# Graph kernel on one Trainium2 core: step counts and running counts of the sort kept in PSUM

## Chip, cores, metric

The kernel runs on one core of a Trainium2 chip. The metric is the device time of one execution in microseconds. The engines are named as in the profile: PE is TensorE (matmuls), PEld its weight loads, DVE is VectorE, ACT is ScalarE, POOL is GpSimd, SP is SyncE. SBUF is the on-chip memory of all engines, PSUM the smaller one (banks of 512 float32 per partition) that PE writes to.

## The reference

`src` names a node for each of 103,125 edges (100,000 random ones and a loop for each of 3,125 nodes), in no order; each edge has 32 features. What is computed, cut to what matters:

```python
row = src                                  # (103125,)
seg_sum = segment_sum(edge_attr, row, 3125)
seg_max = segment_max(edge_attr, row, 3125)
cnt     = segment_sum(ones, row, 3125)
seg_mean = seg_sum / maximum(cnt, 1)
seg_max = where(cnt > 0, seg_max, 0)
h = concatenate([seg_sum, seg_max, seg_mean, u[0]], axis=1)     # 97 columns
h = relu(h @ W1 + b1) @ W2 + b2                                 # 128, then 64
out = layernorm(x + h)                                          # (3125, 64)
```

## The kernel before

The kernel sorts the edges by node itself and then scans the sorted rows. Edges are laid out 128 to a tile, 806 tiles; 8 tiles make a batch, and there are 100 batches and a short last one of 6 tiles. The batches are cut into three parts (16, 64 and 20 batches and the rest). Each part is a counting sort of its own into a DRAM tensor `sorted_s`, followed by scans of the sorted rows along each partition (a running sum and a running maximum that start anew at each node), a carry between partitions, and a gather of the row at each node's end. At the end the three parts are joined for each node and go through the two matrix products and the normalisation.

A node number is split into a high digit (95 values, `HI`) and a low digit (33 values, `LO`). For each tile DVE makes one-hot rows `hot` of both digits (lines 849 and 853). For a batch b the work of placing its edges is:

- PE, `turn_batch` (line 658): one matmul per tile, high digits against low digits, counts how many edges of the tile each of the 95 x 33 nodes has: the "steps", in the PSUM bank `steps_p`, [95, 33 x 8], with the tile as the fastest index. Then 8 transposes of `hot` go to `hot_tp`.
- ACT, `copy_batch` (line 520): it copies the steps to the SBUF tile `steps` [95, 33 x 9], leaving slot 0 of each group of 9 free (line 525), and then the transposes to `hot_t` (line 530).
- DVE, `place_batch` (line 871): line 876 copies the last slot of the running counts of the batch before into slot 0 of the steps. Line 879 is a scan over the 297 slots (state times mask plus step, where the mask `keep_p`, kept in PSUM, is 0 at slot 0 and 1 elsewhere) and gives the running counts `runs` in SBUF. Line 883 casts them to bf16 (`part1`), line 885 subtracts the cast from them and writes the remainder as bf16 (`part2`).
- PE, `match_tiles` and `entry_tiles` (lines 681 and 692): matches within a tile, and a lookup of both parts by the transposed one-hots; ACT sums the matches to ranks (line 541); DVE picks the entry, adds the rank and writes `place` (lines 891, 894, 899).
- POOL, `scatter_group` (line 456): for each tile an indirect DMA (line 447) that writes 128 rows of 32 floats to their places. POOL issues 806 of them and later 3 for mended rows (line 480) and 75 gathers of nodes (line 489).

The order on each engine is written out by hand in the lists `PLAN` and `POOL_PLAN`. Batches alternate between two halves of the buffers (`par`). `place` is a ring of 10 batches: before DVE overwrites a slot it waits until POOL has retired the batch that used it (line 898), so DVE can be up to some 9 batches ahead of POOL. DVE also does counts ahead (line 860), the heads of the segments (lines 1062 and 1063), and the scans (lines 1111 and 1113). The mask is made once, at line 968; the running counts of a part begin from `starts` (line 984).

Of the kernel before, what the change touches and what calls it, by code (L numbers as in the profile page):

```python
# [27 lines left out]
ALU = mybir.AluOpType  # L28
# [3 lines left out]
P = 128  # L32
# [6 lines left out]
LO = 33  # L39
HI = P - LO  # L40
BT = 8
# [14 lines left out]
SLOT = BT + 1  # L56
# [10 lines left out]
FIRST = [sum(PARTS[:s]) for s in range(NP_ + 1)]  # L67
# [49 lines left out]
def gnn_kernel(nc, x, src, edges, u, w1, b1, w2, b2, out):  # L117
# [8 lines left out]
    with ExitStack() as ctx:  # L126
        def sb(name, shape, dt=F32):
            return ctx.enter_context(nc.sbuf_tensor(name, shape, dt))

        def bank(name, dt=F32):  # L130
            return ctx.enter_context(nc.psum_tensor(name, [P, 512 if dt == F32 else 1024], dt))

        def sem(name):
            return ctx.enter_context(nc.semaphore(name))
# [9 lines left out]
        slot_i = sb("slot_i", [P, LO * SLOT], I32)  # L144
# [18 lines left out]
        ends = sb("ends", [P, LO])  # L163
        starts = sb("starts", [P, NP_, LO])
        ones_lo = sb("ones_lo", [P, LO])
        steps = sb("steps", [P, 2, LO, SLOT])
        runs = sb("runs", [P, 2, LO, SLOT])
        part1 = sb("part1", [P, 2, LO, SLOT], BF16)
        part2 = sb("part2", [P, 2, LO, SLOT], BF16)
        picked = sb("picked", [P, BT, LO])  # L170
# [79 lines left out]
        steps_p = bank("steps_p")  # L250
# [2 lines left out]
        cap_p = bank("cap_p")  # L253
        const_p = bank("const_p")
        ramp_p = const_p[:, 0:HI]
        keep_p = const_p[:, P:P + LO * SLOT]


        made = sem("made")
# [8 lines left out]
        dve_step = sem("dve_step")  # L268
# [10 lines left out]
        hot_ready = sem("hot_ready")  # L279
        step_cnt = sem("step_cnt")  # L280
        hot_tr = sem("hot_tr")
        steps_ready = sem("steps_ready")
        hot_t_ready = sem("hot_t_ready")
        parts_ready = sem("parts_ready")
        match_ready = sem("match_ready")
# [233 lines left out]
        def _(act):  # L519
            def copy_batch(b, par, nt=BT):  # L520

                act.wait_ge(step_cnt, b + 1)
                if not (isinstance(b, int) and b < 2):
                    act.wait_ge(parts_ready, b - 1)
                nc.scalar.copy(steps[0:HI, par, :, 1:1 + nt],  # L525
                               steps_p[0:HI, 0:LO * BT].rearrange("p (l t) -> p l t", t=BT)[:, :, 0:nt]).then_inc(steps_ready, 1)
                act.wait_ge(hot_tr, b + 1)
                if not (isinstance(b, int) and b < 2):
                    act.wait_ge(entry_ready, b - 1)
                nc.scalar.copy(hot_t[:, par, 0:nt, :].rearrange("p a b -> p (a b)"),  # L530
                               hot_tp[:, 0:nt * P]).then_inc(hot_t_ready, 1)
# [35 lines left out]
            for step in PLAN:  # L567
# [31 lines left out]
                elif step[0] == "scan":  # L599
                    s, c = step[1], step[2]  # L600
                    k = FIRST_CHUNK[s] + c
                    a, b = CHUNKS[s][c]
# [15 lines left out]
            for k in range(NB + 3):  # L618
                if 0 <= k - 1 < NB:
                    q = k - 1  # L620
# [6 lines left out]
                if k < NB:  # L627
                    a, b = blocks[k]
# [5 lines left out]
                if 0 <= k - 2 < NB:  # L634
                    a, b = blocks[k - 2]
                    act.wait_ge(y_ready, k - 1)
                    nc.scalar.activation(sq[:, a:b, :], y[:, a:b, :], ACT.Square).then_inc(sq_ready, 1)
                if 0 <= k - 3 < NB:
                    a, b = blocks[k - 3]
# [6 lines left out]
        def _(pe):  # L646
# [11 lines left out]
            def turn_batch(b, par, nt=BT):  # L658

                if not (isinstance(b, int) and b < KEPT):  # L660
                    pe.wait_ge(hot_ready, b - (KEPT - 1))
                if not (isinstance(b, int) and b < 1):
                    pe.wait_ge(steps_ready, b)
                one_hot = hot_of(b, par)
                by_tile = steps_p[0:HI, 0:LO * BT].rearrange("p (l t) -> p l t", t=BT)
                for t in range(nt):
                    ins = nc.tensor.matmul(by_tile[:, :, t], one_hot[:, t, 0:HI], one_hot[:, t, HI:P],  # L667
                                           start=True, stop=True)
                ins.then_inc(step_cnt, 1)
                if not (isinstance(b, int) and b < 1):  # L670
                    pe.wait_ge(hot_t_ready, b)
                for t in range(nt):
                    ins = nc.tensor.transpose(hot_tp[:, t * P:(t + 1) * P], one_hot[:, t, :], ident_b[:, :])  # L673
                ins.then_inc(hot_tr, 1)
# [28 lines left out]
            for step in PLAN:  # L703
# [66 lines left out]
                elif step[0] == "heads":  # L770
# [4 lines left out]
                    for j in range(NODE_J):  # L775
                        if j % RING_J == 0:
                            rings += 1
                            pe.wait_ge(heads_hot, rings)
                        ins = nc.tensor.matmul(misc_p[:, 0:M[s]], head_p[:, j % RING_J, :], head_c[:, j % RING_J, 0:M[s]],
                                               start=j == 0, stop=j == NODE_J - 1)  # L780
                        if j % RING_J == RING_J - 1:
                            ins.then_inc(heads_used, 1)
                elif step[0] == "carry":
# [5 lines left out]
                    for k in range(2):  # L789
                        ins = nc.tensor.matmul(misc_p[0:FR, (k + 1) * P:(k + 2) * P], links[:, k, :], ident_b[:, :],  # L790
                                               start=True, stop=True)
# [18 lines left out]
            for k in range(NB + 2):  # L810
                if k >= 2:
                    q = k - 2
                    a, b = blocks[q]
# [3 lines left out]
                    for j in range(a, b):  # L817
                        ins = nc.tensor.matmul(y_banks[q % 2][0:NODE_P, (j - a) * FN:(j - a + 1) * FN],
                                               ht[:, q % 2, (j - a) * NODE_P:(j - a + 1) * NODE_P], w2_c[:, :],
                                               start=True, stop=True)  # L820
                    ins.then_inc(y_p, 1)
                if 1 <= k <= NB:
                    q = k - 1
# [6 lines left out]
                if k < NB:  # L830
                    a, b = blocks[k]
# [4 lines left out]
                    for j in range(a, b):  # L836
                        ins = nc.tensor.transpose([misc_p, cap_p][k % 2][0:3 * FE, (j - a) * NODE_P:(j - a + 1) * NODE_P],
                                                  feat[0:NODE_P, j, :], ident[0:NODE_P, 0:NODE_P])
# [4 lines left out]
        def _(dve):  # L843
            v = nc.vector
            st = Steps()
# [25 lines left out]
            def place_batch(b, par, slot, n0, nt=BT, nxt=BT, ring_used=True, ahead=()):  # L871


                dve.wait_ge(steps_ready, b + 1)
                dve.wait_ge(dve_step, n0)
                v.tensor_copy(steps[0:HI, par, :, 0], runs[0:HI, 1 - par, :, SLOT - 1]).then_inc(dve_step, 1)
                dve.wait_ge(dve_step, n0 + 1)
                flat = lambda a: a[0:HI, par, :, :].rearrange("p a b -> p (a b)")
                v.tensor_tensor_scan(flat(runs), keep_p[0:HI, :], flat(steps), 0.0, ALU.mult, ALU.add).then_inc(dve_step, 1)  # L879
                dve.wait_ge(dve_step, n0 + 2)  # L880
                if not (isinstance(b, int) and b < 2):
                    dve.wait_ge(entry_ready, b - 1)
                v.tensor_copy(flat(part1), flat(runs)).then_inc(dve_step, 1)
                dve.wait_ge(dve_step, n0 + 3)
                v.tensor_tensor(flat(part2), flat(runs), flat(part1), ALU.subtract).then_inc(parts_ready, 1)  # L885
                if nxt and not (isinstance(b, int) and b + 1 < KEPT):
                    hot_batch(b + 1, 1 - par, nxt)
                for a in ahead:
                    count_batch(a, a % 2, 1)
                dve.wait_ge(entry_ready, b + 1)  # L890
                v.tensor_tensor(picked[:, 0:nt, :], entry_p[:, 0:nt * LO].rearrange("p (t l) -> p t l", l=LO),
                                hot_of(b, par)[:, 0:nt, HI:P], ALU.mult).then_inc(picked_ready, 1)
                dve.wait_ge(picked_ready, b + 1)
                v.tensor_reduce(base[:, 0:nt], picked[:, 0:nt, :], AX.X, ALU.add).then_inc(dve_step, 1)
                dve.wait_ge(dve_step, n0 + 4)
                dve.wait_ge(rank_ready, b * 2 + 2)
                if ring_used:
                    dve.wait_ge(scattered, b - GB + 1)
                v.tensor_tensor(place[:, slot, 0:nt], base[:, 0:nt], rank[:, par, 0:nt], ALU.add).then_inc(place_ready, 1)  # L899
# [52 lines left out]
            for step in PLAN:  # L952
                if step[0] == "count":
# [11 lines left out]
                        a1 += 1  # L965
                    if s == 0:
                        dve.wait_ge(made, 5)
                        st.inc(v.tensor_scalar(keep_p, slot_i[:, :], 1.0, None, ALU.min))
                    dve.wait_ge(c_used, a1)
                    if s >= 1:  # L970
                        dve.wait_ge(table_out, 32 * s)
# [8 lines left out]
                elif step[0] == "place":  # L980
                    q, q_last = step[1], step[2]
                    if 2 * q in FIRST:

                        st.inc(v.tensor_copy(runs[0:HI, 1, :, SLOT - 1], starts[0:HI, FIRST.index(2 * q), :]))

                    def place_pair(g, k, n0, short_next=False):

# [38 lines left out]
                elif step[0] == "heads":  # L1026
# [32 lines left out]
                    for j in range(NODE_J):  # L1059
                        if j % RING_J == 0 and rings >= 1:  # L1060
                            dve.wait_ge(heads_used, rings)
                        v.tensor_scalar(head_p[:, j % RING_J, :], ramp[0:NODE_P, 0:P], hp_n[0:NODE_P, j:j + 1], None, ALU.is_equal)
                        ins = v.tensor_scalar(head_c[:, j % RING_J, 0:M[s]], ramp[0:NODE_P, 0:M[s]], hc_n[0:NODE_P, j:j + 1], None,
                                              ALU.is_equal)
# [32 lines left out]
                elif step[0] == "scan":  # L1097
                    s, c = step[1], step[2]
                    k = FIRST_CHUNK[s] + c
                    a, b = CHUNKS[s][c]  # L1100
# [7 lines left out]
                    for f in range(FE):  # L1108
# [4 lines left out]
                        ins = v.tensor_tensor_scan(rs[:, k % 2, 0:n, FE + f], cap_p[:, a:b], xs[:, k % 2, 0:n, f],  # L1113
                                                   before_m, ALU.min, ALU.max)
# [56 lines left out]
                elif step[0] == "join":  # L1171
                    s, h = step[1], step[2]
                    a, b = [0, EARLY_J, NODE_J][h:h + 2]
# [12 lines left out]
            for k in range(NB + 4):  # L1186
                if k < NB:
                    a, b = blocks[k]
# [10 lines left out]
                if 0 <= k - 2 < NB:  # L1199
                    q = k - 2  # L1200
                    a, b = blocks[q]
# [4 lines left out]
                if 0 <= k - 3 < NB:  # L1206
                    a, b = blocks[k - 3]
                    dve.wait_ge(sq_ready, k - 2)
                    v.tensor_reduce(var[:, a:b], sq[:, a:b, :], AX.X, ALU.add).then_inc(var_ready, 1)
                if 0 <= k - 4 < NB:  # L1210
                    q = k - 4
                    a, b = blocks[q]
# [28 lines left out]
```

## Time and profile before

| | us |
|---|---|
| median of 3 runs | 1173.69 (1172.6 to 1173.74) |
| profiled execution, device time | 1171.49 |
| its span, first to last instruction | 1169.7 |

| engine | busy us (share of the span) | instructions |
|---|---|---|
| PE | 591.0 (51%) | 5869 |
| DVE | 738.6 (63%) | 1923 |
| ACT | 386.2 (33%) | 1883 |
| POOL | 874.7 (75%) | 909 |

The costliest groups of the lines around the change, with the mean of one: line 447 (POOL, 806 scatters) 788.5 us, 978 ns; line 879 (DVE scan, 101) 78.0 us, 772 ns; line 885 (DVE subtraction, 101) 47.4 us, 470 ns; line 883 (DVE cast, 101) 34.8 us, 345 ns; line 525 (ACT copy of the steps, 101) 37.9 us, 376 ns; line 530 (ACT copy of the transposes, 101) 102.0 us, 1010 ns. In the chain of work that ended last, POOL has 67% of the span and "issue" 23%.

Such a page is read in this order: which engine is never kept waiting, what its idle time is put down to, and only then how long its instructions last and why. Busy shares mislead where an engine's instructions have fixed gaps between them.

### The profile page before, as it was taken

To read this page: it belongs to the slowest core of one execution; us is meant where nothing else is said; L and a number is where in the kernel's file an instruction comes from. 1 tells how busy PE (TensorE), PEld (TensorE's weight loads), DVE (VectorE), ACT (ScalarE), POOL (GpSimd) and SP (SyncE) were. 2 spreads that over 40 slices of the span, in tenths; PEclk is the share of its full clock that TensorE was granted. 3 is DMA by queue.
4 is the path that set the end of the run, shared out by engine and by line. 5 is a ranking of instruction groups with operands and counts; after the bars stand their busy time and mean duration, and the time that the engine had idled before them with its cause. 6 is when DMAs were issued, how large, how long until landed. Compare 5 with 4: busy or idle time off the path is not lost.

```text
span 1169.7 us, 19548 instructions
## 1 busy us (share of the span) xinstructions
PE 591.0 (51%) x5869; PEld 504.8 (43%) x5869; DVE 738.6 (63%) x1923; ACT 386.2 (33%) x1883; POOL 874.7 (75%) x909
## 2 busy tenths in 40 slices
PE   7899976544754444444437747644413321610036
PEld 6788875443744333444336616534302220500014
DVE  8999977788634443334449657444349999753913
ACT  6444445333643333333321605433302220500003
POOL 4777777777777777777777777777777777777774
PEclk9999999965555555555555555555555555555568
DMA  2010102014010101011010101101045553203511
GB/s 92 14 37 14 37 15 98 23 35 177 17 36 13 35 13 38 16 32 35 13 35 14 35 13 35 36 13 35 13 179 229 222 188 124 71 13 116 212 27 46
DMA packets 37431, 71.62 MB, mean 61 GB/s; under 512 B 17287, under 2 KB 31520, under 8 KB 35714
## 3 DMA queue, kind: packets, MB, share of 16 engines
q1 hardware_dynamic: 6226, 28.50, 7.1%
q0 software_dynamic: 28288, 15.81, 6.0%
q10 hardware_dynamic: 2864, 26.67, 5.8%
q8 instruction: 25, 0.41, 0.1%
q14 instruction: 28, 0.23, 0.1%
HBM read 30.33 MB, written 40.59 MB: 61 GB/s over the span
## 4 chain that ended last, share of the span: by engine, by line
POOL 67%; issue 23%; DMA 4%; DVE 3%; PE 2%; POOLq 1%; ACT 0%; DVEq 0%
POOL sorted L447 64%; POOL got L489 3%; DMA sorted<-rows,place 2%; DVE rs L1111 1%; DVE rs L1113 1%; PE misc_p L654 1%; DMA xs<-sorted 1%; DMA got<-scanned,at_n 0%; DMA scanned<-rs 0%; POOLq L461 0%; POOL mended L480 0%; POOLq L464 0%; POOLq L454 0%; POOLq L126 0%; POOLq L453 0%
## 5 line engine op out<-in xcount | busy, mean ns | idle before, releaser
L447 POOL DMA_INDIRECT sorted<-rows,place x806 | 788.5, 978 | 255.8 <-issue 244.5
L541 ACT ACTIVATE rank_of<-match 128x128 bf16<-128x128 f32 x806 | 209.6, 291 | 332.4 <-PE match L689 217.7
L698 PE MATMUL entry_p<-part,hot_t 95*128 95x33 bf16 x806 | 112.6, 242 | 277.3 <-DVE part L885 277.2
L688 PE MATMUL match<-hot_t 128*128 128x128 bf16 x806 | 175.9, 304 | 97.6 <-ACT hot_t L530 97.6
L698 PEld LDWEIGHTS entry_p<-part,hot_t 95*128 95x128 bf16 x806 | 96.4, 125 | 292.5 <-DVE part L885 291.9
L541 ACT ACTIVATION_READ_ACCUMULATOR rank_of<-match 128x1 f32 x806 | 180.0, 223 | 0.0
L689 PE MATMUL match<-before,ident_b 128*128 128x128 bf16 x806 | 177.9, 307 | 0.0
L899 DVE TENSOR_TENSOR place<-base,rank 128x8 f32 (+2 forms) x101 | 17.5, 173 | 244.0 <-POOLq L454 201.0
L688 PEld LDWEIGHTS match<-hot_t 128*128 128x128 bf16 x806 | 112.0, 141 | 120.6 <-issue 109.6
L525 ACT COPY steps<-steps_p 95x264 f32<-95x264 f32 (+1 forms) x101 | 37.9, 376 | 260.3 <-PE steps_p L667 260.3
L530 ACT COPY hot_t<-hot_tp 128x1024 bf16<-128x1024 bf16 (+1 forms) x101 | 102.0, 1010 | 47.4 <-PE hot_tp L673 47.4
L689 PEld LDWEIGHTS match<-before,ident_b 128*128 128x128 bf16 x806 | 114.8, 142 | 0.3 <-issue 0.3
L699 PE MATMUL entry_p<-part,hot_t 95*128 95x33 bf16 x806 | 113.4, 243 | 0.0
L699 PEld LDWEIGHTS entry_p<-part,hot_t 95*128 95x128 bf16 x806 | 99.7, 127 | 0.0
L673 PE MATMUL hot_tp<-ident_b,hot 128*128 128x128 bf16 x678 | 88.0, 310 | 0.0
L879 DVE TENSOR_TENSOR_SCAN runs<-const_p,steps 95x297 f32<-95x297 f32 x101 | 78.0, 772 | 3.5
L849 DVE TENSOR_TENSOR hot_c<-const_p,hi_b 128x760 bf16<-128x760 f32 (+1 forms) x85 | 79.8, 939 | 0.3 <-issue 0.3
L849 DVE TENSOR_TENSOR hot<-const_p,hi_b 128x760 bf16<-128x760 f32 (+1 forms) x85 | 79.8, 938 | 0.0
L654 PE MATMUL misc_p<-hot_c 128*95 128x33 bf16 x678 | 67.1, 247 | 18.3 <-DVE hot_c L853 17.5
L654 PEld LDWEIGHTS misc_p<-hot_c 128*95 128x95 bf16 x678 | 60.6, 191 | 27.8 <-DVE hot_c L853 20.0
L673 PEld LDWEIGHTS hot_tp<-ident_b,hot 128*128 128x128 bf16 x678 | 72.2, 150 | 0.0
L667 PE MATMUL steps_p<-hot 128*95 128x33 bf16 x678 | 71.5, 273 | 1.1
(173 smaller groups left out, 921.4 us busy)
## 6 DMA issues: line engine op xcount, KB each, us to landing
scanned<-rs ACTq DMA_DIRECT2D x5, 4096.0 KB, 16.5
sorted<-rows,place POOLq DMA_INDIRECT x806, 2.1
rows<-in_edge_attr SPq DMA_DIRECT2D x20, 640.0 KB
xs<-sorted SPq DMA_DIRECT2D x5, 2048.0 KB, 13.8
scanned<-rs ACTq DMA_DIRECT2D x1, 4288.0 KB, 12.8
xs<-sorted SPq DMA_DIRECT2D x1, 2144.0 KB, 8.4
scanned<-rs ACTq DMA_DIRECT2D x1, 1024.0 KB
got<-scanned,at_n POOLq DMA_INDIRECT x50, 2.4
```

The source lines that it names most:

```text
L447: pool.indirect_dma_start(out=sorted_d[s], out_offset=bass.IndirectOffsetOnAxis(ap=place[0:n, slot, t:t + 1], axis=0), in_=rows[0:n, slot, ...
L530: nc.scalar.copy(hot_t[:, par, 0:nt, :].rearrange("p a b -> p (a b)"), hot_tp[:, 0:nt * P]).then_inc(hot_t_ready, 1)
L541: ins = nc.scalar.activation(rank_of[:, par, t, :], match[h][:, (t % (BT // 2)) * P:(t % (BT // 2) + 1) * P], ACT.Relu, accum_out=rank[:, ...
L654: ins = nc.tensor.matmul(misc_p[0:HI, 0:LO], one_hot[:, t, 0:HI], one_hot[:, t, HI:P], start=first and t == 0, stop=final and t == nt - 1)
L667: ins = nc.tensor.matmul(by_tile[:, :, t], one_hot[:, t, 0:HI], one_hot[:, t, HI:P], start=True, stop=True)
L673: ins = nc.tensor.transpose(hot_tp[:, t * P:(t + 1) * P], one_hot[:, t, :], ident_b[:, :])
L688: nc.tensor.matmul(o, hot_t[:, par, t, :], hot_t[:, par, t, :], start=True, stop=False)
L689: ins = nc.tensor.matmul(o, ident_b[:, :], before[:, :], start=False, stop=True)
L698: nc.tensor.matmul(o, hot_t[0:HI, par, t, :], part1[0:HI, par, :, t], start=True, stop=False)
L699: ins = nc.tensor.matmul(o, hot_t[0:HI, par, t, :], part2[0:HI, par, :, t], start=False, stop=True)
L849: ins = v.tensor_tensor(dst[:, 0:nt, 0:HI], ramp_p.unsqueeze(1).to_broadcast([P, nt, HI]), hi_b[:, bass.ds(c, nt)].unsqueeze(2).to_broadca ...
L879: v.tensor_tensor_scan(flat(runs), keep_p[0:HI, :], flat(steps), 0.0, ALU.mult, ALU.add).then_inc(dve_step, 1)
```

## The change

The SBUF tiles `steps` and `runs` are gone. PE writes the steps with a stride of 9 straight into slots 1 to 8 of each group in `steps_p`; DVE copies slot 0 there itself and scans from PSUM. The running counts `runs_p` take the place that the mask had in the bank `const_p`, one buffer for all batches; the mask is now `keep`, in SBUF. ACT's copy of the steps and its semaphore are gone: DVE waits for PE's step counts, and PE, ahead of the next step counts, for DVE's `parts_ready`. All else is unchanged.

```diff
-        steps = sb("steps", [P, 2, LO, SLOT])
-        runs = sb("runs", [P, 2, LO, SLOT])
+        keep = sb("keep", [P, LO * SLOT])
...
-        keep_p = const_p[:, P:P + LO * SLOT]
+        runs_p = const_p[:, P:P + LO * SLOT]
+        steps_in = steps_p[0:HI, 0:LO * SLOT]
...
             def copy_batch(b, par, nt=BT):
 
-                act.wait_ge(step_cnt, b + 1)
-                if not (isinstance(b, int) and b < 2):
-                    act.wait_ge(parts_ready, b - 1)
-                nc.scalar.copy(steps[0:HI, par, :, 1:1 + nt],
-                               steps_p[0:HI, 0:LO * BT].rearrange("p (l t) -> p l t", t=BT)[:, :, 0:nt]).then_inc(steps_ready, 1)
                 act.wait_ge(hot_tr, b + 1)
...
                 if not (isinstance(b, int) and b < 1):
-                    pe.wait_ge(steps_ready, b)
+                    pe.wait_ge(parts_ready, b)
                 one_hot = hot_of(b, par)
-                by_tile = steps_p[0:HI, 0:LO * BT].rearrange("p (l t) -> p l t", t=BT)
+                by_tile = steps_in.rearrange("p (l t) -> p l t", t=SLOT)
                 for t in range(nt):
-                    ins = nc.tensor.matmul(by_tile[:, :, t], one_hot[:, t, 0:HI], one_hot[:, t, HI:P],
+                    ins = nc.tensor.matmul(by_tile[:, :, t + 1], one_hot[:, t, 0:HI], one_hot[:, t, HI:P],
                                            start=True, stop=True)
...
-                dve.wait_ge(steps_ready, b + 1)
+                dve.wait_ge(step_cnt, b + 1)
                 dve.wait_ge(dve_step, n0)
-                v.tensor_copy(steps[0:HI, par, :, 0], runs[0:HI, 1 - par, :, SLOT - 1]).then_inc(dve_step, 1)
+                slots = lambda a: a.rearrange("p (l t) -> p l t", t=SLOT)
+                v.tensor_copy(slots(steps_in)[:, :, 0], slots(runs_p[0:HI, :])[:, :, SLOT - 1]).then_inc(dve_step, 1)
                 dve.wait_ge(dve_step, n0 + 1)
                 flat = lambda a: a[0:HI, par, :, :].rearrange("p a b -> p (a b)")
-                v.tensor_tensor_scan(flat(runs), keep_p[0:HI, :], flat(steps), 0.0, ALU.mult, ALU.add).then_inc(dve_step, 1)
+                if not (isinstance(b, int) and b < 1):
+                    dve.wait_ge(parts_ready, b)
+                v.tensor_tensor_scan(runs_p[0:HI, :], keep[0:HI, :], steps_in, 0.0, ALU.mult, ALU.add).then_inc(dve_step, 1)
                 dve.wait_ge(dve_step, n0 + 2)
                 if not (isinstance(b, int) and b < 2):
                     dve.wait_ge(entry_ready, b - 1)
-                v.tensor_copy(flat(part1), flat(runs)).then_inc(dve_step, 1)
+                v.tensor_copy(flat(part1), runs_p[0:HI, :]).then_inc(dve_step, 1)
                 dve.wait_ge(dve_step, n0 + 3)
-                v.tensor_tensor(flat(part2), flat(runs), flat(part1), ALU.subtract).then_inc(parts_ready, 1)
+                v.tensor_tensor(flat(part2), runs_p[0:HI, :], flat(part1), ALU.subtract).then_inc(parts_ready, 1)
...
-                        st.inc(v.tensor_scalar(keep_p, slot_i[:, :], 1.0, None, ALU.min))
+                        st.inc(v.tensor_scalar(keep[:, :], slot_i[:, :], 1.0, None, ALU.min))
...
-                        st.inc(v.tensor_copy(runs[0:HI, 1, :, SLOT - 1], starts[0:HI, FIRST.index(2 * q), :]))
+                        st.inc(v.tensor_copy(runs_p[0:HI, :].rearrange("p (l t) -> p l t", t=SLOT)[:, :, SLOT - 1], starts[0:HI, FIRST.index(2 * q), :]))
```

## Rows read from the trace of the kernel before

**Rows 1.** Page, costliest groups: busy us, mean ns, idle before and its releaser.

```profile
L447 POOL DMA_INDIRECT sorted<-rows,place x806 | 788.5, 978 | 255.8 <-issue 244.5
```

**Rows 2.** Timeline of POOL, first scatter and last fetch: start, us, instruction, [idle before].

```profile
26.96 1.14 POOL L447 DMA_INDIRECT sorted<-rows,place  x1 [10.38 <-DVE place L899]
...
1158.30 0.95 POOL L489 DMA_INDIRECT got<-scanned,at_n  x1 [0.30 <-issue]
```

**Rows 3.** One stretch, line 447 alone: stretch, its length, busy us, instructions, clock, DMA.

```profile
353.50:434.90 81.40, 61.83 (x64) 0.50 0.08 21
```

**Rows 4.** Timelines of DVE and POOL: first and last crossing of line 883.

```profile
31.53 0.31 DVE L883 CAST part<-runs 95x297 bf16<-95x297 f32 x1
31.61 1.07 POOL L447 DMA_INDIRECT sorted<-rows,place  x1 [0.30 <-issue]
...
1003.84 0.32 DVE L883 CAST part<-runs 95x297 bf16<-95x297 f32 x1
1003.96 1.03 POOL L447 DMA_INDIRECT sorted<-rows,place  x1 [0.30 <-issue]
```

**Rows 5.** Timelines of DVE and POOL: first and last crossing of line 885.

```profile
160.85 0.47 DVE L885 TENSOR_TENSOR part<-runs,part 95x297 bf16<-95x297 f32 x1
161.01 1.15 POOL L447 DMA_INDIRECT sorted<-rows,place  x1 [0.31 <-issue]
...
1015.31 0.47 DVE L885 TENSOR_TENSOR part<-runs,part 95x297 bf16<-95x297 f32 x1
1015.47 1.15 POOL L447 DMA_INDIRECT sorted<-rows,place  x1 [0.30 <-issue]
```

**Rows 6.** Timelines of DVE and POOL: line 879, first and last; line 1154.

```profile
159.46 0.77 DVE L879 TENSOR_TENSOR_SCAN runs<-const_p,steps 95x297 f32<-95x297 f32 x1
159.73 0.97 POOL L447 DMA_INDIRECT sorted<-rows,place  x1 [0.30 <-issue]
...
1013.92 0.77 DVE L879 TENSOR_TENSOR_SCAN runs<-const_p,steps 95x297 f32<-95x297 f32 x1
1014.19 0.97 POOL L447 DMA_INDIRECT sorted<-rows,place  x1 [0.30 <-issue]
...
1037.43 1.82 DVE L1154 TENSOR_TENSOR x_s<-x_s,match 125x1600 f32<-125x1600 f32 x1
1038.64 0.97 POOL L447 DMA_INDIRECT sorted<-rows,place  x1 [0.30 <-issue]
```

**Rows 7.** Groups of DVE by line and shape: busy us, mean ns, idle before, releasers.

```profile
L876 DVE COPY steps<-runs 95x33 f32<-95x33 f32 x101 | 21.2, 210 | 14.0 <-issue 11.4 <-ACT steps L525 0.9 <-DVE mend_at L1095 0.6
...
L1076 DVE TENSOR_SCALAR misc_p<-misc_p 128x512 f32<-128x512 f32 x1 | 0.7, 690 | 0.0
...
L906 DVE TENSOR_SCALAR hi_f<-key_f 128x670 f32<-128x670 f32 x1 | 0.5, 512 | 0.0
```

**Rows 8.** Timeline of all engines in the first batch.

```profile
20.90 1.01 ACT L530 COPY hot_t<-hot_tp 128x1024 bf16<-128x1024 bf16 x1 [0.48 <-PE hot_tp L673]
...
23.21 0.47 DVE L885 TENSOR_TENSOR part<-runs,part 95x297 bf16<-95x297 f32 x1
...
23.54 0.32 PE L689 MATMUL match<-before,ident_b 128*128 128x128 bf16 x1
...
23.74 0.22 PE L698 MATMUL entry_p<-part,hot_t 95*128 95x33 bf16 x1
```

**Rows 9.** Timelines of DVE and POOL: batch 96, its places and its first scatter.

```profile
996.78 0.17 DVE L899 TENSOR_TENSOR place<-base,rank 128x8 uint32<-128x8 f32 x1
...
1012.92 0.97 POOL L447 DMA_INDIRECT sorted<-rows,place  x1 [0.30 <-issue]
```

**Rows 10.** Timelines around line 1166, and line 447 while heads are made.

```profile
1041.57 1.82 DVE L1166 SCALAR_TENSOR_TENSOR x_s<-x_mean,x_s 125x1600 f32<-125x1600 f32 x1
1042.51 1.73 POOL L447 DMA_INDIRECT sorted<-rows,place  x1 [0.30 <-issue]
...
673.40:694.40 21.00, 16.27 (x16) 0.50 0.06 13
```

More of the change, by code:

```diff
@@ L281, in gnn_kernel @@
         hot_tr = sem("hot_tr")
-        steps_ready = sem("steps_ready")
         hot_t_ready = sem("hot_t_ready")
```

## Prediction

> **What bounds the kernel now.** I read the costliest groups first. POOL's scatter (line 447, 806 indirect transfers of 128 rows) is the largest, and the idle time ahead of it is almost all "issue": it waits for nobody [rows 1]. Then POOL's timeline end to end: its first scatter starts at 26.96 us after a real wait of 10.38 us, its last fetch at 1158.30 us, and the span is over 11.4 us later [rows 2]. In between each of its 884 transfers starts 0.30 us after the one before has ended. So the time is three pieces: 26.96 us until the first places are known, 1131.3 us in which POOL never waits for another engine, 11.4 us of tail. Whatever ACT, PE and DVE save in the middle is worth nothing by itself. Two things can move the end: when the first scatter starts, and how long one of POOL's instructions lasts.
>
> So the next look is at the durations of POOL's instructions. In a long stretch with no outlier, 64 scatters take 61.83 us, 0.966 each [rows 3]. The mean over all is 0.978 [rows 1]. 806 scatters lose 788.5 - 806 x 0.966 = 9.9 us to something (9.6 if single durations near 0.967 count as plain). I therefore laid POOL's and DVE's timelines side by side. The long scatters have a pattern. A DVE instruction of two particular lines is running when the scatter starts, and the scatter is longer by (end of the DVE instruction) - (start of the scatter) - 0.13 us:
> - the cast of the running counts, line 883, crosses the start of a scatter 27 times. In the first, it ends at 31.84, the scatter started at 31.61, so 0.10 is expected and 1.07 - 0.967 = 0.10 is seen; in the last 0.07 and 0.06 [rows 4]. Over the 27 the rule gives 2.41 us and the durations show 2.42.
> - the subtraction, line 885, crosses 23 times: 161.32 - 161.01 - 0.13 = 0.18 in the first, and 1.15 - 0.967 = 0.18 is seen; the last is the same [rows 5]. Over the 23 the rule gives 4.43 us, and 4.41 is seen.
>
> Together 6.83 us in POOL's row, every bit of it on the path that sets the end.
>
> **Who doesn't do this** matters as much. The scan of line 879 (mask in PSUM, steps in SBUF) crosses 30 starts, for which the rule would give 8.13 us; the scatters stay at 0.96 to 0.97 [rows 6]. An addition with its first input in SBUF and its second in PSUM (line 1154) covers one start whole and costs nothing [rows 6]. What holds POOL up is thus an instruction that takes both inputs from SBUF (line 885), or a single-input one from SBUF to SBUF that runs two elements a cycle (line 883, 297 elements in 0.31 us).
>
> **The change, part by part.**
> - ACT's copy of the steps goes. On ACT it was followed by the copy of hot_t, which waited another 0.48 us for PE's transposes in the first batch [rows 8]; so ACT is no earlier at what PE needs. DVE waits for the step counts themselves instead, but of its idle time ahead of line 876 only 0.9 us in the whole run was ACT's doing [rows 7]. Worth 0.
> - PE's matmuls write the same columns at another stride. Their new wait (parts_ready of the batch before) is one that the entry matmuls just ahead of them on PE had already passed. DVE's new wait for parts_ready is for its own instruction, long done; nobody is held. Both 0. No DMA and no queue is moved.
> - The cast at line 883 reads PSUM. SBUF to SBUF, 670 elements took 0.512 us, two a cycle (670 at 0.52 ns is 0.349, and 0.163 fixed); PSUM to PSUM, 512 took 0.690, one a cycle (0.533 and 0.157 fixed) [rows 7]. So the cast becomes 297 x 1.04 ns + 0.16 = 0.46 us, 0.15 longer, and no longer a two-a-cycle instruction. Its stalls of 2.41 us go.
> - The subtraction reads running counts from PSUM and part1 from SBUF: one SBUF input, like the rows that cost nothing [rows 6]. Its 4.43 us go.
> - The scan takes the mask from SBUF and the steps from PSUM, the other way round; still one SBUF input, so 0. The small copy of line 876 goes from PSUM to PSUM, fixed cost the same as above: 0.
> - **At the start** this chain is on the path: the subtraction ends at 23.68 and the first entry matmul starts at 23.74, 0.06 later, while PE's last match matmul had started at 23.54, on an engine that overlaps them [rows 8]. DVE was the last to arrive, by a hair, and being later still it counts in full. Bounds: 0 (if the PSUM cast is as fast as before) to 0.5 (five DVE instructions now touch PSUM, each dearer by 0.07 in the worst case, a third of line 876's whole 0.21). I take +0.15, from the two rows of the same operation.
> - **What covers DVE's extra 0.15 a batch** afterwards is its lead over POOL. After the lead has been built up its least is at batch 96: places written at 996.95, first used at 1012.92, 15.97 us [rows 9]. A dozen batches at 0.15 since the lead was last full is 2 us of it. If the lead were gone, each 0.15 would count in full.
>
> Sum: -2.41 - 4.43 + 0.15 = -6.7 us. The profiled execution took 1171.49 us (span 1169.7 and 1.8 around it), 2.2 below the median of 1173.69; it would become 1164.8, and the median 1173.69 - 6.7 = **1167.0 us**.
>
> **What else may shift.** DVE's other blocking instructions stay, but where they fall against POOL may move. Line 1166 (1.82 us, two SBUF inputs) costs a scatter 0.76 now [rows 10]; as it is longer than POOL's cycle of 1.27, it must cross one start, for 0.42 to 1.69. The heads of part 1 (lines 1062 and 1063, SBUF to SBUF) fall into a stretch whose 16 scatters last 16.27 us, 0.81 more than 16 x 0.966 [rows 10]; they could cost none, or twice that and a little. That is -1.1 to +1.9. With 0 to 0.5 for the start and 0.6 for how medians scatter: 1165.2 to 1169.9.
>
> **A rule that speaks against this.** The trace puts 4.4 of the 6.8 us on line 885 [rows 5], and there the cast had ended before the scatter started, so it can't be the culprit. The Trainium skill, SBUF — State Buffer, section "Who interferes with whom", holds that an instruction with two SBUF inputs takes only the read side of the port pair that DVE shares with GpSimd, and infers that writing descriptors needs the write side. By that only the cast would have held the scatters: -2.4 + 0.15 instead of -6.7. The same section says that an instruction with at most one SBUF input outside the two-port modes never gets in the way; by that, the trace agrees in the 30 crossings of the scan.
>
> **The rivals.**
> 1. Only the cast is cured. Mechanism: the subtraction's stalls belong to its place (writing part2 to SBUF with POOL starting) and not to its inputs. -2.41 + 0.15 gives 1171.4, within 0.2%. For it: such stalls come only with this line's turn. Against: lines of other kinds in the same loop cross starts freely. 0.05.
> 2. The cast still holds POOL from PSUM, the subtraction doesn't. Then its 27 crossings stay and each costs 0.15 more, since the cast ends that much later: -4.43 + 27 x 0.15 + 0.15 = -0.2, 1173.5, within 0.2%. Against: the PSUM row at one element a cycle [rows 7], and one-a-cycle instructions with one SBUF input cross freely [rows 6]. 0.03.
> 3. The scan with its mask in SBUF as first input takes the shared path. Then its 30 crossings cost 8.13: -6.83 + 8.13 + 0.15 = +1.4, 1175.1, within 0.2%. Against: line 1154, of that very form, cost nothing, though that is one crossing [rows 6]. 0.04.
> 4. Slower: any DVE instruction that mixes SBUF and PSUM in the new order holds POOL, scan and subtraction alike. The cast is cured, the subtraction's 4.43 stay, the scan adds 8.13: -2.41 + 8.13 + 0.15 = +5.9, 1179.6. It decides as soon as more than 2.3 + 6.7 = 9 us of new stalls come up. Against it the same rows as for 3 [rows 6]. 0.05.
>
> **How the numbers follow.** The forecast has 0.83. A measurement of this kernel can tell about 0.2% (2.3 us) from no change. Faster by more: the forecast, 0.83. Within: rivals 1 to 3, 0.12. Slower: rival 4, 0.05. The range is the forecast's own, 1165.2 to 1169.9; the rivals, 0.17 together, lie outside it.
>
> **What the profile afterwards would show.** Right: scatters at 0.96 to 0.97 wherever lines 883 and 885 cross them, the sum for line 447 down from 788.5 to about 781.7; the cast near 0.46; the first scatter at 27.1; POOL's idle time still "issue" and the copy of the steps gone from ACT with nothing else earlier. Wrong: scatters of 1.15 still there when the subtraction crosses (rival 1), or new long ones under the scan (3, 4); a wait of POOL for line 899 anywhere but at the start (the lead is gone); or the heads' stalls grown by more than a microsecond or two.

## The result, and the profile after

| | before | after |
|---|---|---|
| median, same chip, 5 runs each | 1173.69 (1170.55 to 1176.29) | 1165.63 (1164.81 to 1167.26) |
| profiled execution | 1171.49 | 1165.63 |
| its span | 1169.7 | 1163.7 |

The ratio is 0.9935, with a 95% interval of 0.992 to 0.9951: 5.8 to 9.4 us less, clear of the 0.2% that this kernel's measurement can tell. The two profiled executions differ by 6.0 us of span.

The kernel after is three lines shorter, so its line numbers are: scatter 446, slot copy 871, scan 876, cast 880, subtraction 882, places 896, residual 1163. From its page, the costliest groups (busy us, mean ns, idle before and its releaser; to be held against [rows 1]):

```profile
L446 POOL DMA_INDIRECT sorted<-rows,place x806 | 781.5, 970 | 255.9 <-issue 244.5
```

From its groups of DVE by line and shape:

```profile
L876 DVE TENSOR_TENSOR_SCAN const_p<-keep,steps_p 95x297 f32<-95x297 f32 x101 | 78.4, 776 | 7.3 <-DVE steps_p L871 0.7
L880 DVE CAST part<-const_p 95x297 bf16<-95x297 f32 x101 | 47.1, 466 | 6.5
L882 DVE TENSOR_TENSOR part<-const_p,part 95x297 bf16<-95x297 f32 x101 | 47.0, 465 | 3.4
```

DVE is busier (747.6 us after 738.6), the cast alone by 12.3 us, and the kernel is faster. POOL's 806 scatters take 7.0 us less and its idle time is the same 0.30 us ahead of each. Why is in its timeline and DVE's, where the three lines cross starts of scatters (first and last crossing of the cast, 36 in all; of the subtraction, 19; the first of the scan's 45), to be held against [rows 4 to 6]:

```profile
31.68 0.46 DVE L880 CAST part<-const_p 95x297 bf16<-95x297 f32 x1
31.76 0.97 POOL L446 DMA_INDIRECT sorted<-rows,place  x1 [0.30 <-issue]
...
1003.66 0.46 DVE L880 CAST part<-const_p 95x297 bf16<-95x297 f32 x1
1003.79 0.97 POOL L446 DMA_INDIRECT sorted<-rows,place  x1 [0.30 <-issue]
...
55.77 0.47 DVE L882 TENSOR_TENSOR part<-const_p,part 95x297 bf16<-95x297 f32 x1
55.91 0.97 POOL L446 DMA_INDIRECT sorted<-rows,place  x1 [0.30 <-issue]
...
914.48 0.47 DVE L882 TENSOR_TENSOR part<-const_p,part 95x297 bf16<-95x297 f32 x1
914.78 0.97 POOL L446 DMA_INDIRECT sorted<-rows,place  x1 [0.30 <-issue]
...
46.60 0.78 DVE L876 TENSOR_TENSOR_SCAN const_p<-keep,steps_p 95x297 f32<-95x297 f32 x1
47.02 0.97 POOL L446 DMA_INDIRECT sorted<-rows,place  x1 [0.31 <-issue]
```

By the rule of the prediction these crossings would have cost 5.9 us (cast), 2.4 (subtraction) and 10.0 (scan). All of them together show 0.15 at most.

The span's 6.0 us add up: -7.0 in the scatters, +0.16 at the start, +0.9 in POOL's gathers of nodes. The tail, from the end of POOL's last gather to the end of the span, is the same (10.4 us both times). The start and the place where the 0.9 comes from (timelines of POOL and DVE; start, us, instruction, [idle before]):

```profile
27.12 1.14 POOL L446 DMA_INDIRECT sorted<-rows,place  x1 [10.54 <-DVE place L896]
...
1114.67 0.82 DVE L1173 TENSOR_TENSOR feat<-feat,got 125x640 f32<-125x640 f32 x1 [10.86 <-DMA got<-scanned,at_n]
1114.72 1.60 POOL L488 DMA_INDIRECT got<-scanned,at_n  x1 [0.30 <-issue]
...
1116.27 0.82 DVE L1178 TENSOR_TENSOR feat<-feat,lift 125x640 f32<-125x640 f32 x1
1116.62 1.29 POOL L488 DMA_INDIRECT got<-scanned,at_n  x1 [0.31 <-issue]
```

These are the joins: three DVE instructions in a row, each with two SBUF inputs of 640 elements. They begin when a gather has landed, here 0.05 us ahead of a start of POOL. An undisturbed gather takes 0.95 us, so the first join costs 0.65, and the third (line 1178) crosses the next start and costs 0.34. Before, the first join began 0.01 us behind such a start and cost nothing, and the second cost 0.21. Nothing of the change touches this; it is where it fell.

### The profile page after: what moved, and what is told of

It is laid out like the page before. It is cut to its first block, busy times and chain, and to the rows that moved or that the text cites. A ratio compares the mean times of both kernels' runs of the same rounds, so it can differ in the third digit from the quotient of the medians.

```text
span 1163.7 us, 19413 instructions
## 1 busy us (share of the span) xinstructions
PE 594.4 (51%) x5869; PEld 509.6 (44%) x5869; DVE 747.6 (64%) x1923; ACT 348.3 (30%) x1782; POOL 868.6 (75%) x909
## 4 chain that ended last, share of the span: by engine, by line
POOL 68%; issue 23%; DVE 4%; PE 2%; DMA 2%; POOLq 1%; ACT 0%; DVEq 0%
POOL sorted L446 64%; POOL got L488 3%; DVE rs L1108 1%; DVE rs L1110 1%; PE misc_p L648 1%; DMA xs<-sorted 1%; DMA scanned<-rs 0%; DMA got<-scanned,at_n 0%; PE entry_p L692 0%; DVE hot_c L843 0%; DMA sorted<-rows,place 0%; POOLq L460 0%; PE match L682 0%; PE entry_p L693 0%; ACT hot_t L524 0%
## 5 line engine op out<-in xcount | busy, mean ns | idle before, releaser
L446 POOL DMA_INDIRECT sorted<-rows,place x806 | 781.5, 970 | 255.9 <-issue 244.5
L682 PE MATMUL match<-hot_t 128*128 128x128 bf16 x806 | 179.3, 309 | 97.5 <-ACT hot_t L524 97.5
L683 PE MATMUL match<-before,ident_b 128*128 128x128 bf16 x806 | 181.4, 312 | 0.0
L876 DVE TENSOR_TENSOR_SCAN const_p<-keep,steps_p 95x297 f32<-95x297 f32 x101 | 78.4, 776 | 7.3 <-DVE steps_p L871 0.7
L661 PEld LDWEIGHTS steps_p<-hot 128*95 128x95 bf16 x678 | 61.7, 191 | 9.2 <-DVE hot L847 8.8
```

Source lines behind the costliest of these rows:

```text
L446: pool.indirect_dma_start(out=sorted_d[s], out_offset=bass.IndirectOffsetOnAxis(ap=place[0:n, slot, t:t + 1], axis=0), in_=rows[0:n, slot, ...
L661: ins = nc.tensor.matmul(by_tile[:, :, t + 1], one_hot[:, t, 0:HI], one_hot[:, t, HI:P], start=True, stop=True)
L682: nc.tensor.matmul(o, hot_t[:, par, t, :], hot_t[:, par, t, :], start=True, stop=False)
L683: ins = nc.tensor.matmul(o, ident_b[:, :], before[:, :], start=False, stop=True)
L876: v.tensor_tensor_scan(runs_p[0:HI, :], keep[0:HI, :], steps_in, 0.0, ALU.mult, ALU.add).then_inc(dve_step, 1)
```

## The experiments

The kernels of each group ran on the same chip, beside runs of the kernel before. The theory: a DVE instruction holds up the start of POOL's transfer if it takes two tensors from SBUF, or one at two elements a cycle, and by nothing else. The rivals: only the cast does; only the subtraction; ACT's lighter load was part of the gain. In all counts of crossings, the prediction's too, one is counted where the DVE instruction has run for more than 0.04 us when POOL's starts, and where it ends more than 0.13 us after that start. What happens when the two start closer together is told in the last section.

**1. Before, with only the cast cured** (zero_p is a zero in PSUM, written once).

```diff
-                v.tensor_copy(flat(part1), flat(runs)).then_inc(dve_step, 1)
+                v.tensor_tensor(flat(part1), zero_p[0:HI, :].to_broadcast([HI, LO * SLOT]), flat(runs), ALU.add).then_inc(dve_step, 1)
```

> The kernel before with one edit: line 883's cast is done as an addition of a zero that lies in PSUM, so it has one SBUF input and runs one element a cycle; the subtraction keeps its two SBUF inputs. Theory (each of the two instructions holds POOL by itself): the cast lasts about 0.46 us and its crossings cost nothing; the subtraction's stay at 0.15 to 0.18 each. With the 4.4 us of the subtraction left and 2.4 of the cast gone the span falls by about 2.3 to 1167.4 us; where the batches fall against POOL's cycle may move that by 2. Rival (the stalls are all the cast's, or follow from it): they all go and the span falls to 1163.

Measured: ratio 0.9985 (0.9971 to 0.9998), medians 1171.25 against 1172.84. The timelines of DVE and POOL, first crossing of the cast and last of the subtraction:

```profile
31.68 0.46 DVE L884 TENSOR_TENSOR part<-const_p,runs 95x297 bf16<-95x297 f32 x1
31.76 0.97 POOL L448 DMA_INDIRECT sorted<-rows,place  x1 [0.30 <-issue]
...
1013.90 0.47 DVE L886 TENSOR_TENSOR part<-runs,part 95x297 bf16<-95x297 f32 x1
1014.14 1.07 POOL L448 DMA_INDIRECT sorted<-rows,place  x1 [0.30 <-issue]
```

The cast crosses 31 starts and costs 0.03 us in all, as expected. But the subtraction now crosses 38 starts instead of 23 and costs 6.5 us (the rule gives 6.5): the scatters' sum is 788.2 us, practically that of before. The stalls moved rather than went, since each instruction's stalls depend on where the batch falls against POOL's cycle. The median's 1.6 us of gain, near the expected 2.3, isn't in this profiled execution: its span of 1173.6 us missed the 1167.4 that was expected, with the stalls unchanged in sum and a tail 4.0 us longer (below). No trace shows where the median's gain came from. The rival is out: subtractions hold POOL while no cast does.

**2. After, with only the subtraction cured.**

```diff
+                v.tensor_copy(runs[0:HI, :], runs_p[0:HI, :]).then_inc(dve_step, 1)
+                dve.wait_ge(dve_step, n0 + 3)
...
-                v.tensor_copy(flat(part1), runs_p[0:HI, :]).then_inc(dve_step, 1)
+                v.tensor_copy(flat(part1), runs[0:HI, :]).then_inc(dve_step, 1)
```

> The kernel after with one more DVE instruction: the running counts are copied from PSUM to SBUF (about 0.46 us) and the cast reads that copy, as before two elements a cycle; the subtraction still reads them from PSUM. Theory: the subtraction's crossings cost nothing, those of the cast cost (its end - the scatter's start - 0.13) again, 2.4 us in all as before, up to 4 if more of its 101 instances meet a start; the first scatter comes 0.35 us later than after the change (+0.5 copy, -0.15 cast). Span 1163.7 + 2.4 + 0.35 = 1166.5 us, 1165 to 1168.5. Rival (the cast holds nobody, only the subtraction does): span 1164.1, no long scatter under the cast.

Measured: ratio 0.9954 (0.9938 to 0.9969), span 1166.9. Timelines of DVE and POOL, a crossing of the cast and one of the subtraction:

```profile
710.57 0.32 DVE L883 CAST part<-runs 95x297 bf16<-95x297 f32 x1
710.65 1.07 POOL L447 DMA_INDIRECT sorted<-rows,place  x1 [0.30 <-issue]
...
1005.63 0.46 DVE L885 TENSOR_TENSOR part<-const_p,part 95x297 bf16<-95x297 f32 x1
1005.79 0.96 POOL L447 DMA_INDIRECT sorted<-rows,place  x1 [0.30 <-issue]
```

Each instruction did what the theory says: 38 crossings of the subtraction cost nothing, and a cast that crosses costs the scatter 0.1. The sum missed: only 3 casts crossed a start, 0.26 us instead of 2.4 or more, and the span's 1166.9 owes 2.5 us to a longer tail. So the span met its range for the wrong reason.

**3. Before, with only the mask moved to SBUF.**

```diff
-        keep_p = const_p[:, P:P + LO * SLOT]
+        keep_p = sb("keep", [P, LO * SLOT])
```

> The kernel before with one edit: the mask moves to SBUF, nothing else. The scan then has both inputs in SBUF for 0.77 us of each batch. Theory (two SBUF inputs hold POOL): scatters that start under the scan last up to 0.6 us longer; with the 30 crossings of the trace before that is 8.1 us beside the 6.8 already there, span about 1177.8 us, 1174 to 1182. Rival (only a two-a-cycle cast holds POOL, or a scan reads its mask otherwise): no scatter under the scan is longer than 0.97, span 1169.7.

Measured: ratio 1.0028 (1.0016 to 1.004), slower, span 1174.9. Timelines of DVE and POOL, the first crossing of the scan and the last, of 29, to be held against [rows 6]:

```profile
159.38 0.77 DVE L879 TENSOR_TENSOR_SCAN runs<-keep,steps 95x297 f32<-95x297 f32 x1
159.66 1.28 POOL L447 DMA_INDIRECT sorted<-rows,place  x1 [0.30 <-issue]
...
998.86 0.77 DVE L879 TENSOR_TENSOR_SCAN runs<-keep,steps 95x297 f32<-95x297 f32 x1
998.92 1.49 POOL L447 DMA_INDIRECT sorted<-rows,place  x1 [0.30 <-issue]
```

The same scan, as long as before, that cost nothing with its mask in PSUM now costs 6.4 us. One operand's place is the only difference. The span lies in its range, near the low end: the median rose by 3.9 us and not by 8, and the trace shows two terms smaller than expected. A scan lets go about 0.19 us ahead of its recorded end instead of 0.13, 1.5 us less over the 29. And the subtraction crossed only 6 starts now (1.5 us instead of 4.4), as POOL's starts, moved by the scan, fall elsewhere.

**4. After, with ACT's copy put back.**

```diff
+                act.wait_ge(step_cnt, b + 1)
+                nc.scalar.copy(spare[0:HI, :, 1:1 + nt],
+                               steps_in.rearrange("p (l t) -> p l t", t=SLOT)[:, :, 1:1 + nt]).then_inc(steps_ready, 1)
...
-                dve.wait_ge(step_cnt, b + 1)
+                dve.wait_ge(steps_ready, b + 1)
```

> The kernel after with ACT's copy of the steps put back, into a tile that nobody reads, and with DVE waiting for it as before. Theory: nothing of the gain was ACT's, since ACT's copy of the transposes waited for PE anyway and DVE comes late to the steps: span 1163.7 us within 0.5, ratio to the kernel after 1.000. Rival (part of the gain came from the lighter ACT and the earlier DVE): span 1164.7 or more, and POOL's first scatter later than 27.12.

Measured: span 1164.1, ratio to before 0.9956 (0.994 to 0.9972). The scatters sum to 781.7 us (781.5 without the copy) and the first starts at 27.11 (27.12). ACT gave nothing in the trace. The medians alone would leave 0.2% open: 0.9956 here, 0.9935 and 0.9941 for the kernel after in its two groups, with intervals that overlap.

**5. After, with only the running counts back in SBUF.**

```diff
-        runs_p = const_p[:, P:P + LO * SLOT]
+        runs_p = runs[:, :]
```

> The kernel after with one part undone: the running counts lie in SBUF again (one buffer), while the steps stay in PSUM and the mask in SBUF. The cast is then two elements a cycle again and the subtraction has two SBUF inputs. Theory: all of the gain hangs on this operand; the stalls under the two lines come back to 5 to 8 us together, the first scatter comes at 26.96, and the time is that of the kernel before, ratio 0.998 to 1.001. Rival (the steps written straight to PSUM or ACT's missing copy carry part of it): ratio 0.996 or less and less than 4 us under the two lines.

Measured: ratio 0.999 (0.9978 to 1.0002), medians 1173.6 against 1174.86. The timelines, last crossings of cast and subtraction:

```profile
924.38 0.47 DVE L883 TENSOR_TENSOR part<-runs,part 95x297 bf16<-95x297 f32 x1
924.54 1.15 POOL L447 DMA_INDIRECT sorted<-rows,place  x1 [0.30 <-issue]
...
1008.91 0.31 DVE L881 CAST part<-runs 95x297 bf16<-95x297 f32 x1
1008.97 1.09 POOL L447 DMA_INDIRECT sorted<-rows,place  x1 [0.31 <-issue]
```

40 casts cost 2.9 us and 13 subtractions 2.5; the scatters' sum is back at 788.3 and the first scatter at 26.97. With the steps straight in PSUM and no copy on ACT, but the running counts in SBUF, the gain is gone. It hangs on this one operand.

**6. The kernel after again, on the chip of runs 5, 7 and 8.**

> The kernel after, unchanged, on the chip of this group of runs, so that the others have it beside them. Theory: scatters that start under the scan, the cast or the subtraction last 0.96 to 0.97 us; the sum of line 446 is 781.5 us within 1.5; ratio to before 0.9935 to 0.996. Where the span minus the end of POOL's last gather is over 12 us, the clock granted in the last 13 us is 0.65 or less; where it is near 10.5, it is 0.7 or more.

Measured: ratio 0.9941 (0.9921 to 0.9961), median 1167.33 against 1174.86. Scatters 782.9 us, first at 27.11. The result repeats. Its tail was 10.3 us, at a granted clock of 1.0 (2.4 GHz) in its first 7 us.

**7. After, with more filler matmuls in the tail** (`WARM_0, WARM = 18, 6` for `18, 4`).

> The kernel after with one number changed: 6 instead of 4 filler matmuls per four nodes in the tail. Theory (the tail's length follows the clock that TensorE is granted there, and runs of one kernel differ by up to 4 us by it): in all runs the time from POOL's last gather to the end is near 10.5 us, the spread of the times gets narrower than after's and the median falls by 0 to 2 us. Rival (the clock in the tail doesn't matter or more filler is in the way): the same median and spread, or a tail longer by about 1 us in all runs.

Measured: ratio 0.9948 (0.9934 to 0.9963), median 1169.47 against 1167.33 for run 6. The expectation missed: the tail of the profiled execution is 12.2 us and not near 10.5. The spans of all six run from 1166.0 to 1168.6 where those of run 6 run from 1164.2 to 1170.2. The spread is narrower, but the median is 2.1 us higher and not lower. More filler bought nothing; whether it removes the slowest tails isn't settled by so few runs.

**8. Run 7, and the row means of x in PSUM.**

```diff
-        x_mean = sb("x_mean", [NODE_P, NODE_J])
...
+        x_mean = match[0][0:NODE_P, 208:208 + NODE_J]
```

> The kernel of the run before this one (6 filler matmuls) and one more operand moved: the row means of x lie in PSUM, so that the 1.82 us instruction that subtracts them has one SBUF input instead of two. Theory: the scatter that starts under it, 1.64 us long in the kernel after, lasts 0.97; 0.67 us less for POOL and nothing else changed. Rival: the scatter stays long, 1.4 to 2.6 us, as the instruction itself is as long as before.

Measured: ratio 0.9935 (0.992 to 0.995), median 1167.63: the same as the kernel after beside it. Timelines of DVE and POOL, to be held against [rows 10]:

```profile
1036.96 1.82 DVE L1163 SCALAR_TENSOR_TENSOR x_s<-match,x_s 125x1600 f32<-125x1600 f32 x1
1037.22 0.97 POOL L446 DMA_INDIRECT sorted<-rows,place  x1 [0.30 <-issue]
```

The instruction is as long as before and covers the start whole; with two SBUF inputs it would have cost 1.43 us, and it cost nothing. So the theory holds for another operation, another line and another PSUM bank, in the one crossing that there is. The gain is real in POOL's row and too small to be seen in the median.

## Why the prediction was right

- **What bounds**: right. POOL waited for another engine only at the start (10.54 us); the extra 9 us of DVE work are hidden.
- **The stalls go**: right, and by the named mechanism. The scatters' sum was to fall from 788.5 to about 781.7 us and is 781.5. Runs 3, 5 and 8 show that the operands' places decide it, runs 1 and 2 that cast and subtraction do it each by itself (the cast in only three crossings).
- **The rule for a stall**: its size was right, its condition incomplete. The prediction says that it holds whenever the instruction is running when the scatter starts. In the trace before, 28 subtractions were, and not 23. The five that had begun 0.042 us or less ahead cost nothing, where the rule gives 1.9 us (rows in the last section). The sum of -6.7 wasn't touched, as it was taken from the stalls seen.
- **One input from SBUF at one element a cycle is free**: this half of the theory rests on the trace before. A reduction with its input and its output in SBUF ran over a whole start, for which the rule gives 1.18 us, and cost nothing (timelines of DVE and POOL of the kernel before, below). The reductions of line 894, likewise, crossed 43 starts (5.2 us by the rule) and cost nothing.

```profile
1039.41 1.82 DVE L1159 TENSOR_REDUCE x_mean<-x_s 125x25 f32<-125x1600 f32 x1
1039.92 0.97 POOL L447 DMA_INDIRECT sorted<-rows,place  x1 [0.30 <-issue]
```

- **ACT's copy and the new waits are worth nothing**: right. The copy of hot_t started at 20.89 us instead of 20.90; the time freed became idle time ahead of it, 2.83 us instead of 0.48 (timeline of the first batch, to be held against [rows 8]):

```profile
20.89 1.01 ACT L524 COPY hot_t<-hot_tp 128x1024 bf16<-128x1024 bf16 x1 [2.83 <-PE hot_tp L667]
```

- **The cast costs 0.46 us, the first scatter comes at 27.1**: 0.466 and 27.12.
- **The lead pays for the rest**: right. At batch 96 (places written at 991.41, first used at 1006.33) it is 14.9 us after 16.0, a loss of 1.1 where up to 2 was allowed.
- **Rivals 1 to 4**: all fall with the crossings after the change. Rival 3 misjudged which order matters: the scan holds POOL with both inputs in SBUF (run 3) and not with one, whichever it is.
- **The inference about the ports**: the Trainium skill, SBUF — State Buffer, section "Who interferes with whom", infers that writing descriptors needs only the write side of the shared ports, which would have let only the cast hold POOL. Run 1 speaks against this inference (38 subtractions, 6.5 us, beside casts that cost nothing), and so does run 3 (29 scans, 6.4 us). The same section's rule, that a DVE instruction with two SBUF inputs contends with a GpSimd instruction that reads SBUF, agrees with both runs if POOL reads SBUF when it issues such a DMA; the places lie there, but no run tested that. The measurement decides: two SBUF inputs are enough to hold an indirect DMA of POOL at its start. Half a microsecond later POOL's instruction meets the casts alone (last section), and there the trace agrees with the inference.
- **A term that was left out**: "What else may shift" listed line 1166 and the heads, and not the joins of the gather stage, which gave back 0.8 us (0.65 + 0.34 now, 0.21 before). The two terms that were listed hardly moved (0.67 after 0.76, and 0.9 both times).
- **Size**: -6.7 us forecast; -6.0 in span, -8.1 between the medians of the first comparison (the profiled execution of the kernel before was 2.2 us below its median, that of the kernel after was its median), and -6.9 by run 6's ratio of 0.9941 (0.0059 x 1173.7). The forecast lies inside the interval.
- **Where I took too much for granted**: rivals 2 to 4 were priced with the crossings of the trace before. Runs 1 to 3 show that their number isn't a property of the instruction: 23 subtractions crossed before, 38 in run 1 and 6 in run 3. A price that is a count of coincidences needs a wide range; only "none at all" can be forecast sharply.

## What to carry to other kernels

When an engine that issues indirect DMAs sets the time, look at the durations of its instructions and not only at its waits, and lay the slow ones beside what DVE is already running at their start. In such a kernel each DVE instruction should have at most one SBUF input and not run two elements a cycle from SBUF; one operand in PSUM cures it, even where that makes DVE's own instruction half as long again. Cure all such instructions of a loop together: curing one can hand its stalls to the next, as in run 1.

## What the runs showed of the hardware that was not expected

How long DVE's instruction has been running when POOL's starts decides who waits. The stalls of POOL come only where the DVE instruction (cast, subtraction or scan) had begun 0.045 us or more ahead of POOL's. In 20 cases in the traces of the kernel before and of runs 1, 2, 3 and 5 it had begun 0 to 0.042 us ahead, and there POOL's transfer lasted 0.96 to 0.98 us as if undisturbed, while DVE's instruction took longer: the subtraction 0.50 to 0.54 us instead of 0.47, the cast 0.36 to 0.39 instead of 0.31, the scan of run 3 0.83 instead of 0.77. The scan of the kernel before, with its mask in PSUM, was as long as always in the three such cases (0.77). Two subtractions of the kernel before that were held, 0.03 and 0.04 us ahead of POOL (timelines of DVE and POOL, to be held against [rows 5], where the lead is 0.16):

```profile
924.74 0.53 DVE L885 TENSOR_TENSOR part<-runs,part 95x297 bf16<-95x297 f32 x1
924.77 0.97 POOL L447 DMA_INDIRECT sorted<-rows,place  x1 [0.30 <-issue]
...
218.66 0.54 DVE L885 TENSOR_TENSOR part<-runs,part 95x297 bf16<-95x297 f32 x1
218.70 0.96 POOL L447 DMA_INDIRECT sorted<-rows,place  x1 [0.30 <-issue]
```

POOL's instruction also holds DVE later on, and there the two kinds differ. In the trace before, all 19 casts that began 0.53 to 0.74 us after a start of POOL ended 1.08 us after it; they took 0.34 to 0.55 us instead of 0.31, which is why the mean of line 883 was 0.345. The 16 subtractions that began in the same stretch, with two SBUF inputs, took their 0.47, and the cast from PSUM was never longer than usual after the change. The first of the 19, beside a scatter that [rows 6] shows (it started at 159.73):

```profile
160.26 0.55 DVE L883 CAST part<-runs 95x297 bf16<-95x297 f32 x1
```

At one element a cycle it made no difference to DVE's own duration where the operands lie: 297 elements took 0.465 us copied from PSUM to SBUF (run 2), 0.465 added from one input in PSUM and one in SBUF (run 1), and 0.468 subtracted with both in SBUF (run 3).

The tail of the kernel, from POOL's last gather to the end, differs by up to 4 us between executions, and it goes with the clock that TensorE was granted in its first 7 us. In the profiled executions: 14.4 us at 0.50 (run 1, all at 1.2 GHz), 13.0 at 0.64 (run 2), 11.5 to 12.2 at 0.82 to 0.85 (runs 3, 4, 7), 10.0 to 10.8 at 0.96 to 1.00 (after, runs 5, 6, 8); only the kernel before is off that line, with 10.4 at 0.82. The stretches of the slowest and of the kernel after (stretch, its length, PE busy us, instructions, granted clock, DMA):

```profile
1159.20:1166.20 7.00, 6.78 (x22) 0.50 0.20 56
```

```profile
1153.30:1160.30 7.00, 4.35 (x25) 1.00 0.22 66
```

PE is busy for 6.8 us with 22 instructions, where at the full clock 25 take 4.4, and in run 1 the chain that ended last goes through PE for most of this stretch. Across whole runs of the first comparison, by contrast, the mean clock of the kernel after was 0.59 to 0.81 and its times stayed within 0.2% of each other: while POOL sets the pace, PE's clock hardly matters. That the clock causes the long tails was not shown; run 7 was meant to and doesn't settle it.
